# Graph network: one-hots made in every peaks and sums stage, with compare operands in PSUM

**Profiler page.** How to read it: one execution, slowest core, us unless ns; L and a number is a source line. 1 busy time by engine, 2 the same in 40 slices (tenths; PEclk the granted TensorE clock), 3 DMA queues, 4 the chain that set the end, 5 groups by cost and what they waited for, 6 DMA issues and landing times. The chain is left out here.

```text
span 8248.8 us, 151370 instructions
## 1 busy us (share of the span) xinstructions
PE 3636.9 (44%) x47504; PEld 2808.1 (34%) x47504; DVE 5612.6 (68%) x9207; ACT 1185.4 (14%) x1356; POOL 5532.2 (67%) x5224
## 2 busy tenths in 40 slices
PE   2586787766466000387755661000133333333331
PEld 0255566666456000265554560000122222222221
DVE  2256899999789998199999899962224444444442
ACT  0010000000000776000000005752101111111110
POOL 0005777778887770578877877777357777777776
PEclk9999996677788555558999985555555555555555
DMA  2113445588688996146665888964122222222221
GB/s 94 47 48 75 125 126 187 190 277 288 221 294 259 320 326 234 29 137 196 219 187 163 275 279 284 324 232 129 59 55 78 78 78 78 78 78 78 78 78 54
DMA packets 640649, 1327.74 MB, mean 161 GB/s; under 512 B 183990, under 2 KB 288988, under 8 KB 640570
## 3 DMA queue, kind: packets, MB, share of 16 engines
q1 hardware_dynamic: 343226, 912.58, 32.5%
q0 software_dynamic: 174048, 205.59, 10.7%
q10 hardware_dynamic: 123296, 208.71, 7.1%
HBM read 823.79 MB, written 502.55 MB: 161 GB/s over the span
## 5 line engine op out<-in xcount | busy, mean ns | idle before, releaser
L623 POOL DMA_INDIRECT got<-table,src_i x3232 | 3653.2, 1130 | 985.4 <-issue 985.4
L1577 POOL DMA_INDIRECT e_got<-b_table,e_index x1616 | 1549.6, 959 | 499.7 <-issue 420.3
L1614 DVE TENSOR_TENSOR e_pre<-e_a,e_got 128x256 f32<-128x256 f32 x404 | 179.3, 444 | 1122.3 <-DMA e_got<-b_table,e_index 1102.9
L1660 PE MATMUL e_tp<-ident,e_pre 128*128 128x128 f32 x808 | 277.3, 447 | 1167.2 <-DVE e_pre L1614 1167.2
L1368 DVE TENSOR_TENSOR_SCAN s_run<-s_same,msg 128x1552 f32<-128x1552 bf16 x202 | 684.1, 3387 | 15.9 <-ACT s_same L1325 8.9
L1059 PE MATMUL fp<-pp,x_t 128*128 128x98 bf16 x9696 | 540.4, 222 | 337.9 <-DVE x_t L1016 170.4
L1332 ACT ACTIVATE acc<-s_run 128x1552 f32<-128x1552 f32 x202 | 602.2, 2981 | 562.7 <-DVE s_run L1368 295.5
L1225 PE MATMUL segps<-ident,last 128*97 128x128 f32 x2 | 1.0, 498 | 1461.3 <-PEq L136 1461.3
L1059 PEld LDWEIGHTS fp<-pp,x_t 128*128 128x128 bf16 x9696 | 508.9, 107 | 369.4 <-issue 192.3
L547 POOL DMA_INDIRECT a_starts<-xn,start_i x98 | 95.6, 975 | 757.0 <-DVE xn L591 728.3
L1669 PE MATMUL e_mp<-w_sb,e_hid 64*128 64x64 f32 x3232 | 452.2, 430 | 222.5 <-ACT e_hid L1686 114.6
(11 more groups left out here) (263 smaller groups left out, 7617.5 us busy)
## 6 DMA issues: line engine op xcount, KB each, us to landing
rows<-acc SPq DMA_DIRECT2D x202, 776.0 KB
s_back<-flow SPq DMA_DIRECT2D x202, 528.0 KB
u_lo<-edge_hots SPq DMA_DIRECT2D x202, 512.0 KB, 4.6
x_ti<-lane_hots SPq DMA_DIRECT2D x202, 512.0 KB
flow<-got ACTq DMA_DIRECT2D x138, 528.0 KB, 3.6
got<-table,src_i POOLq DMA_INDIRECT x3232
row_starts<-zero ACTq DMA_DIRECT2D x202, 256.0 KB
edge_hots<-g_lo SPq DMA_DIRECT2D x101, 512.0 KB
```

Source lines behind the costliest of these rows:

```text
L623: pool.indirect_dma_start(got[:, r, t], None, table, bass.IndirectOffsetOnAxis(ap=src_i[:, b * BT + t:b * BT + t + 1], axis=0)).then_inc(g ...
L1577: pool.indirect_dma_start(got[:, u, t], None, b_table, bass.IndirectOffsetOnAxis(ap=index[:, u, t:t + 1], axis=0)).then_inc(gathered[u], 16)
```

**Old kernel.**

| what | before |
|---|---|
| time, median of 3 (lowest to highest) | 8225.61 us (8225.06 to 8230.73) |
| the profiled execution's own time | 8250.72 us |
| its span in the profile | 8248.8 us |
| TensorE (matmul) busy | 3636.9 us, 44% |
| VectorE busy | 5612.6 us, 68% |
| ScalarE busy | 1185.4 us, 14% |
| GpSimd busy | 5532.2 us, 67% |
| moved by DMA | 1327.74 MB, mean 161 GB/s |
| mean granted TensorE clock | 0.686 of full speed |

**Computes.**

```python
def _kgconv(x, src, dst, e, ...):          # twice
    x = x @ W.T + b
    x_i, x_j = x[dst], x[src]
    alpha = leaky_relu(x_i @ ai_w.T + ai_b + (x_j @ aj_w.T + aj_b) + (e @ ew_w.T + ew_b))
    m = segment_max(alpha, src)
    ex = exp(alpha - m[src])
    s = segment_sum(ex, src)
    alpha = ex / (s[src] + 1e-16)
    return relu(segment_sum(alpha * (x_j + e), dst))
h = maximum(layernorm(x), 0); x = x + two_kgconv_layers(h, edge_index, edge_attr)
h = maximum(layernorm(x), 0)
msg = relu(concat(h[dst], h[src] - h[dst]) @ W1 + b1) @ W2 + b2
return x + segment_max(msg, dst)           # 0 where a node has no edge
```

**Modification.**

- `peaks` and `sums_by_src` make `hot_lo` on VectorE in each batch, in two buffers; the DRAM tensor `edge_hots`, its store and its loads are gone.
- One operand of VectorE's compares and products moves to PSUM: the numbers 0 to 127 (`number_words`), the doubled values (`words`, filled for one batch and then for up to 32 batches at a time) and, in `messages`, the weights (`share`, likewise).
- The attribute terms of the first stage: the attributes are now the stationary side (128 by 128) and the vectors the moving side of 8 columns; all of them run ahead of the histogram, in 26 slabs of 16 column blocks, four loads in flight; ScalarE copies the result from PSUM straight into `z`, and the trip through DRAM (`term_rows`) is gone.
- In layer two 17 of 25 turns (16 before) of gathered rows are written by ScalarE's queue before the messages, and 12 (11 before) ahead of the exponential.

```diff
-KEPT_EARLY = (TURNS * 3 // 4, TURNS * 16 // 25)
-EXP_AFTER = (TURNS * 16 // 25, TURNS * 11 // 25)
+QW = W // QUARTERS
+SLAB = 16
+SLABS = -(-QW // SLAB)
+KEPT_EARLY = (TURNS * 3 // 4, TURNS * 17 // 25)
+EXP_AFTER = (TURNS * 16 // 25, TURNS * 12 // 25)
...
+                    def load(c):
+                        m = slice(c * SLAB * P, min((c + 1) * SLAB, QW) * P)
+                        act.dma_start(attr_in[:, c % RING, 0:m.stop - m.start], attr_t[:, m]).then_inc(attr_loaded[c % RING], 16)
+                    for c in range(min(RING, SLABS)):
+                        load(c)
+                    for c in range(SLABS):
+                        act.wait_ge(terms_ready, c + 1)
+                        if c + RING < SLABS:
+                            load(c + RING)
+                        if c % RING == RING - 1 or c == SLABS - 1:
+                            g = c // RING
+                            low, high = g * RING * SLAB, min((c + 1) * SLAB, QW)
+                            for k in range(2):
+                                act.activation(z[k][:, :].rearrange("p (q m) -> p q m", q=QUARTERS)[:, :, low:high],
+                                               terms_p[g % 2][:, 0:high - low, k * QUARTERS:(k + 1) * QUARTERS].rearrange("p m q -> p q m"),
+                                               ACT.Copy).then_inc(terms_copied, 1)
...
+                    def attr_terms(c):
+                        g = c // RING
+                        pe.wait_ge(attr_loaded[c % RING], 16 * (g + 1))
+                        if g > 1 and c % RING == 0:
+                            pe.wait_ge(terms_copied, 2 * (g - 1))
+                        for m in range(c * SLAB, min((c + 1) * SLAB, QW)):
+                            last = pe.matmul(terms_p[g % 2][:, m - g * RING * SLAB],
+                                             attr_in[:, c % RING, (m - c * SLAB) * P:(m - c * SLAB + 1) * P],
+                                             v_q[:, :, :].rearrange("p k q -> p (k q)"), start=True, stop=True)
+                        last.then_inc(terms_ready, 1)
...
-                    over_batches(pe, attr_terms, 0, FIRST_TURNS)
+                    for c in range(SLABS):
+                        attr_terms(c)
                     add_batch(0, 0, start=True)
                     with pe.Fori(0, TURNS // 2) as i:
                         for u in range(1, 2 * RING + 1):
                             add_batch(i * (2 * RING) + u, u % RING)
-                            if u % 2 == 0:
-                                attr_terms((i + FIRST_TURNS) * RING + u // 2, u // 2 % RING, i + (FIRST_TURNS + u // 2 // RING + 1))
...
+        def spread_some(dve, spread, words, pairs, begin, end, filled, nth):
+            dve.tensor_copy(words[:, 0:(end - begin) * 3 * BT], as_words(pairs[:, begin * BT:end * BT].rearrange("p t k a -> p (t k a)"))).then_inc(filled, 1)
+            dve.wait_ge(filled, nth)
...
# peaks
-                hot_lo = sb(f"g_lo{tag}", [P, RING, BT * P], BF16, c)
+                hot_lo = sb(f"g_lo{tag}", [P, 2, BT, P], BF16, c)
+                number_words = pb(f"g_io{tag}", [P, P // 2], F32, c)
+                numbers = number_words[:, :].bitcast(BF16)
+                words = pb(f"g_sp{tag}", [P, 2 * RING * RING * 3 * BT], F32, c)
+                spread = words[:, :].bitcast(BF16).rearrange("p (t k a) -> p t k a", k=3, a=2)
...
-                        onehot_rows(dve, hot_blk[k][:, :, :], lead_pair, b, NBE).then_inc(hot_ready, 1)
-                        if fresh:
-                            dve.wait_ge(lo_moved[r], 16 * turn)
-                            onehot_rows(dve, hot_lo[:, r].rearrange("p (t l) -> p t l", l=P), lo_pair, b, P).then_inc(lo_ready, 1)
+                        onehot_rows(dve, hot_blk[k][:, :, :], lead_pair, b, NBE, numbers).then_inc(hot_ready, 1)
+                        onehot_rows(dve, hot_lo[:, k], lo_pair, b, P, numbers).then_inc(lo_ready, 1)
                         dve.wait_ge(hot_ready, b + 1)
                         dve.tensor_scalar(hot_big[:, k], hot_blk[k][:, :, :], BIG, None, ALU.mult).then_inc(val_ready, 1)
-                        value_columns(dve, hot_val[:, k], hot_blk[k][:, :, :], parts, b).then_inc(val_ready, 1)
+                        value_columns(dve, hot_val[:, k], hot_blk[k][:, :, :], spread, b, since).then_inc(val_ready, 1)
...
# lookups
-                fp = [pb(f"fp{tag}{j}", [P, HB, P], F32, c) for j in range(4)]
+                fp = [pb(f"fp{tag}{j}", [P, HB, P // 2 * count], F32, c) for j in range(4)]
+                number_words = None if count == 2 else pb(f"x_io{tag}", [P, P // 2], F32, c)
+                numbers = iota_b if count == 2 else number_words[:, :].bitcast(BF16)
...
# sums_by_src
-                        onehot_rows(dve, hot_blk[k][:, :, :], blk_pair, b, NBE).then_inc(hot_ready, 1)
+                        onehot_rows(dve, hot_blk[k][:, :, :], blk_pair, b, NBE, numbers).then_inc(hot_ready, 1)
                         dve.wait_ge(added, b + 1)
+                        onehot_rows(dve, hot_lo[:, k], lo_pair, b, P, numbers).then_inc(lo_ready, 1)
                         dve.wait_ge(hot_ready, b + 1)
-                        value_columns(dve, hot_val[:, k], hot_blk[k][:, :, :], parts, b).then_inc(val_ready, 1)
+                        value_columns(dve, hot_val[:, k], hot_blk[k][:, :, :], spread, b, since).then_inc(val_ready, 1)
...
# messages
-                        w = weight[:, bass.ds(b * BT, BT)]
+                        w = share[:, bass.ds(b * BT - since * BT, BT)]
```

More of the change, by code:

```diff
@@ L50 @@
 QUARTERS = P // R
-SPAN = P * BT // QUARTERS
+QW = W // QUARTERS
+SLAB = 16
+SLABS = -(-QW // SLAB)
 TURNS = NBATCH // RING
-FIRST_TURNS = (TURNS + 1) // 2
 assert TURNS % 2 == 1
-KEPT_EARLY = (TURNS * 3 // 4, TURNS * 16 // 25)
-EXP_AFTER = (TURNS * 16 // 25, TURNS * 11 // 25)
+KEPT_EARLY = (TURNS * 3 // 4, TURNS * 17 // 25)
+EXP_AFTER = (TURNS * 16 // 25, TURNS * 12 // 25)
 assert TURNS - KEPT_EARLY[0] <= EXP_AFTER[1]
@@ L172, in gnn_kernel @@
         lane_hots = dram("lane_hots", [P, W * P], BF16)
-        edge_hots = dram("edge_hots", [P, W * P], BF16)
-        term_rows = dram("term_rows", [2 * QUARTERS, EP // QUARTERS], F32)
         src_i = sb("src_i", [P, W], I32)
@@ L242, in gnn_kernel @@
             v_q = sb("v_q", [P, 2, QUARTERS], F32, c)
[L243 to L246, removed]
+            attr_in = sb("attr_in", [P, RING, SLAB * P], F32, c)
+            terms_p = [pb(f"terms_p{j}", [P, RING * SLAB, 2 * QUARTERS], F32, c) for j in range(2)]
+            v_ready, terms_ready, terms_copied = (sem(f"t_{n}") for n in ("v", "re", "co"))
             attr_loaded = [sem(f"t_lo{r}") for r in range(RING)]
-            terms_out = [sem(f"t_ou{r}") for r in range(RING)]
             edges_in, small_in, made = sem("edges_in"), sem("small_in"), sem("made")
@@ L275, in _ @@
                     sp.wait_ge(zeroed, 1)
-                    sp.dma_start(a_starts.rearrange("(p t) f -> p (t f)", p=P), z[0][:, :]).then_inc(filled, 16)
+                    sp.dma_start(a_starts.rearrange("(p t) f -> p (t f)", p=P), zeros[:, :]).then_inc(filled, 16)
                     sp.dma_start(table[NP:TABLE, :], zero[:, 0:FW]).then_inc(filled, 16)
@@ L292, in _ @@
                         sp.wait_ge(dig_out[k], 16 * ((BITS + 2 - k) // 2))
[L293 to L298, removed]
@@ L351, in _ @@
                     dve.wait_ge(made, 5)
-                    dve.memset(z[0][:, :], 0.0).then_inc(zeroed, 1)
+                    dve.memset(zeros[:, :], 0.0).then_inc(zeroed, 1)
                     then(dve.tensor_scalar(ident[:, :], iota[:, :], lane[:, 0:1], None, ALU.is_equal))
@@ L377, in _ @@
                     then(dve.tensor_tensor(through[:, :], through[:, :], strad[:, :], ALU.mult))
-                    then(dve.memset(zeros[:, :], 0.0))
+                    dve.wait_ge(zeroed, 1)
                     then(dve.tensor_tensor_scan(goes_on[:, 1:W], cont[:, 1:W], zeros[:, 1:W], 1.0, ALU.mult, ALU.add))
@@ L696, in split, with onehot_rows @@
             then(dve.tensor_tensor(parts[:, 2], rest, parts[:, 1], ALU.subtract))
-        def onehot_rows(dve, out, pairs, b, width):
+        def onehot_rows(dve, out, pairs, b, width, numbers):
             half = width // 2
             return dve.tensor_tensor(out.rearrange("p t (n a) -> p t n a", a=2),
-                                     iota_b[:, 0:width].rearrange("p (n a) -> p n a", a=2).unsqueeze(1).to_broadcast([P, BT, half, 2]),
+                                     numbers[:, 0:width].rearrange("p (n a) -> p n a", a=2).unsqueeze(1).to_broadcast([P, BT, half, 2]),
                                      pairs[:, bass.ds(b * BT, BT), :].unsqueeze(2).to_broadcast([P, BT, half, 2]), ALU.is_equal)
@@ L827, in _, with as_words, value_columns @@
                     dve.wait_ge(over, n + 2)
-        def value_columns(dve, out, hot_blk, pairs, b):
+        def as_words(ap):
+            return ap.bitcast(F32)
```

(113 more changed lines are left out.)

**After the run.** Change in run time: -2.5%.

The changed kernel takes 8018.01 us (8016.99 to 8018.43, four runs) where the kernel before, run beside it, took 8226.47 us: a ratio of 0.9746, with a 95% interval of 0.9729 to 0.9762. Its profiled execution took 8018.33 us, with a span of 8016.4 us.

What follows compares the result with a forecast made beforehand. VectorE was taken to bound the kernel where the change acts, starving only at layer two's end. 285 - 110 + 20, about 195 us, and a small gain before layer one's exponential gave 8015 us, between 7925 and 8110.

Steps and rivals of the forecast that it cites:

- The first stage: Attribute terms and histogram before the layers: stage ends near 340 us instead of near 625 us, 285 us less.
- the attribute terms done by 165 us: First stage: with large loads, four in flight, the attribute terms are done by about 165 us.
- the histogram at VectorE's pace in 170 us: First stage, after the terms: histogram runs at about 1.7 us per batch, 170 us in all.
- the forecast's own rounding: First stage: terms by about 165 us and histogram of 170 us, with the stage's end put near 340 us.
- One-hots on VectorE's path: Three stages that had loaded them: 1.22 us each, adding about 105 us in layer two's peaks, some 90 in each sums.
- The copies to PSUM: Copying VectorE operands to PSUM adds about 45 us over four stages.
- Layer one: Layer one grows by about 110 us, apart from a small gain where it waits for gathers before its exponential.
- the gain at the wait before the exponential: Layer one, waiting for gathers before its exponential: a small gain, given no number.
- Layer two: Path grows by 215 us, but losing the starved tail of about 240 us leaves it 20 us shorter.
- this starved tail: End of layer two, VectorE waiting on late gathers: about 240 us, removed as gathers get in beside one-hots read from PSUM.
- The way to a slower kernel: PSUM operand halves VectorE's rate for bfloat16 products and compares: some 1250 us more, about 9270 us; chance of slower 0.08.

**Why the total came out right, and which steps did not.**

**The main cause.** The gain of 208 us comes from the first stage. With only that part of the change the kernel took 7998 us, 233 us less than before; in the traces the stage ends 228 us earlier (the norm behind it at 420.1 instead of 648.1 us). A wait for loads went with it. This is the group of the attribute terms' products in the kernel before, in which TensorE waited 243 us for the attributes:

```profile
L457 PE MATMUL terms_p<-attr_in,v_q 128*8 128x512 f32 x202 | 188.8, 1038 | 243.5 <-DMA attr_in<-in_attr_t 242.6 <-DVE v_q L362 0.9
```

In the changed kernel no such wait is left, and TensorE is busy for the whole of the terms. All the rest, one-hots made again and operands in PSUM, together made the kernel some 20 us slower. Of the two, each depends on the other:

| us | operands in SBUF | operands in PSUM |
|---|---|---|
| one-hots stored and loaded | 7998 | 7769 |
| one-hots made again | 8023 | 8018 (the change) |

All four kernels have the new first stage. The one of 7998 us has ScalarE write 16 and 11 turns of gathered rows in layer two, as before; the other three write 17 and 12.

**The first stage: right direction, 285 us forecast, 228 measured.** The forecast had the attribute terms done by 165 us and the histogram at VectorE's pace in 170 us, and gave no price for the terms' products on TensorE. The terms ended at 213 us. They began 10 us later than before (41 instead of 31 us): beside the four large loads, issued in the first 3 us, the issue of the node features took 15.6 us instead of 5.4, and the small loads that the terms need came behind it. Then 404 products (two records each) took 172 us, 0.43 us each, with TensorE busy throughout, so loads were not their limit. The histogram took 185 us, 1.83 us per batch: VectorE was busy 165 of the 185 us and TensorE 171, and VectorE waited another 16 us for it. The mis-sized terms are 48 us of terms and 15 us of histogram; the forecast's own rounding, from 335 to 340 us, took back 5 of them.

**One-hots on VectorE's path: right, a little too dear.** Forecast were about 105 us in the peaks of layer two and 90 us in each sums. Made again instead of loaded, they cost 93 us in the peaks and 83 and 84 us in the sums where the operands lie in PSUM, with everything else alike; where they lie in SBUF it was 101, 84 and 84 us. VectorE was full in those stages of the changed kernel (in layer two 430 of 435 us in the peaks, 299 of 300 us in the sums), and the instruction took 1.22 us as forecast.

**The copies to PSUM: near.** Forecast were 45 us over four stages, the peaks and sums of both layers. Against a kernel with the operands in SBUF and everything else as changed, these four took 34 us longer and the two message stages 9 us, 43 us together.

**Layer one: 110 us more and a small gain forecast, 64 us more measured.** The step that was mis-sized is the gain at the wait before the exponential, given without a number; the total of 8015 us leaves some 15 us for it, and it was 38 us. In the kernel before VectorE waited 39.7 us there, because ScalarE first had to write 65 gathered batches. The row has the sum of both layers' waits, their count and the longest, which is that of layer one:

```profile
DVE parts_c L693 <- ACT z L1185: 41.4, 2, 39.7
```

In the changed kernel ScalarE was ready, and the stretch shrank from 46.4 to 8.5 us. The operands in PSUM did that: with them back in SBUF it was 46.4 us again. The one-hots and copies of layer one came to 103 us.

**Layer two: 20 us less forecast, 45 less measured, but the reason given was not needed.** In its messages VectorE starved in the kernel before, because gathers came late: it waited 242 us for loads. The row names the load that is issued right behind that of the gathered rows:

```profile
DVE msg L1357 <- DMA s_att<-in_edge_attr: 241.8, 18, 16.3
```

The forecast said that gathers which get in more easily beside PSUM operands would end early and take away this starved tail. They do end early: the last one starts 2125 us after the layer's start instead of 2317. But with all operands back in SBUF, and one-hots still made again, the tail was gone as well, and the time was 8023 us against 8018. There the messages began 184 us later than before, because VectorE had the one-hots to make, and the last gather came 70 us earlier: 254 us together, a little more than the tail; by this sum neither would have removed it alone. So the one-hots turned the wait for gathers into work on VectorE, and the PSUM operands had no tail left to remove. Where the one-hots were streamed, the PSUM operands did what was forecast: 7769 instead of 7998 us, the tail gone (messages and what follows 745 us, not 989) and the wait before the exponential too. Each of the two is enough without the other, and the forecast had counted on one of them.

So the total, 8015 us forecast and 8018 measured, came out by luck, through errors that cancelled: the first stage saved 57 us less than forecast, but layer one cost 46 us less than its 110, 15 of which the total had already counted, and layer two saved 25 us more.

**How an operand in SBUF holds up a gather.** Timeline of the kernel before, messages of layer two; columns are start, length, engine, line, operation:

```profile
5150.95 0.94 POOL L623 DMA_INDIRECT got<-table,src_i  x1 [0.30 <-issue]
5151.87 1.23 DVE L1357 TENSOR_TENSOR msg<-s_back,z 128x1040 f32<-128x1040 f32 x1
...
5152.20 1.71 POOL L623 DMA_INDIRECT got<-table,src_i  x1 [0.31 <-issue]
5153.00 0.69 DVE L1359 TENSOR_TENSOR msg<-s_att,z 128x512 f32<-128x512 f32 x1
5153.91 0.38 DVE L1363 SCALAR_TENSOR_TENSOR msg<-s_run,cont,msg 128x97 f32<-128x97 f32 x1 [0.21 <-DVE msg L1359]
5154.21 0.94 POOL L623 DMA_INDIRECT got<-table,src_i  x1 [0.30 <-issue]
```

The same stretch of the changed kernel:

```profile
5251.44 0.94 POOL L611 DMA_INDIRECT got<-table,src_i  x1 [0.30 <-issue]
5252.12 1.22 DVE L1341 TENSOR_TENSOR msg<-s_back,s_share 128x1040 f32<-128x1040 f32 x1
...
5252.69 0.94 POOL L611 DMA_INDIRECT got<-table,src_i  x1 [0.30 <-issue]
5253.25 0.68 DVE L1343 TENSOR_TENSOR msg<-s_att,s_share 128x512 f32<-128x512 f32 x1
5253.93 0.94 POOL L611 DMA_INDIRECT got<-table,src_i  x1 [0.30 <-issue]
```

Before, a gather that falls into the two products with both inputs in SBUF takes 1.71 us and ends 0.22 us behind the second of them; afterwards every gather of the stretch takes 0.94 us. DMA engines are as busy in both (0.92 and 0.94 of the stretch), so they are not the reason. The Trainium skill, page "SBUF — State Buffer", section "SBUF: two separate sides", says that VectorE and GpSimd share a pair of ports, and that an instruction of VectorE with two SBUF inputs keeps out a GpSimd operation that reads SBUF. The trace agrees: 1.71 us beside two SBUF inputs, 0.94 us where one lies in PSUM.

Gathers per 100 us in layer two, from the counts of its gathers in windows of the traces:

| stage | before | operands in SBUF, one-hots made | operands in PSUM, one-hots streamed | the change |
|---|---|---|---|---|
| peaks | 61 | 70 | 80 | 80 |
| sums | 49 | 68 | 80 | 80 |
| messages | 70 | 70 | 78 | 78 |
| last gather, us from the layer's start | 2317 | 2247 | 2077 | 2125 |
| messages begin, us from the layer's start | 1501 | 1685 | 1527 | 1703 |

**The way to a slower kernel did not come.** That was a PSUM operand halving VectorE's rate in the 16-bit one-hots and products; the one-hot took 1215 ns instead of 1218 and the value columns 1392 instead of 1401.

**What stays open.** Within the first stage, the order of the work, the size of the loads, the turned products and the copy without the trip through DRAM were not tried apart. The change in how many turns ScalarE writes ahead of the exponential and the messages was not tried alone.

**What to carry to other kernels.**

Before an engine is given work to save transfers, see whether it is the one that sets the end of that stage: remaking the one-hots cost 249 us where nothing else held VectorE up and only 25 us where it was going to wait for gathers anyway. Where GpSimd gathers beside VectorE, one input in PSUM lets the gathers through, but it pays only where something waits for them. When several parts are changed at once and touch the same wait, run them apart: here two of them took away the same tail, and the better kernel, at 7769 us, has one of them: the operands in PSUM, without the one-hots made again.

**What was not expected of the hardware.**

With operands in SBUF the number of gathers in the sums follows VectorE's instructions in whole steps. One gather got in per batch before (105 in 215 us, at 2.1 us per batch), and two in the longer batch with the one-hot (197 in 290 us, at 2.9 us), so a busier VectorE let more gathers through. The loads of one-hots were gone there as well, but with operands in PSUM they made no difference: 80 gathers per 100 us with them, at 300 GB/s of traffic, and without them.

The granted TensorE clock in the sums of layer two was 0.89 of full speed before and 0.50 after (1.00 is 2.4 GHz and 0.50 is 1.2 GHz; a figure between is a mean over the stretch). It did not fall there: in both kernels the sums began at 0.50, after TensorE had waited 30 us. Before, TensorE ran its first 32 products without a pause, in 4.2 us; in the 10 us behind them the clock was 1.00, and 0.91 over the rest of the stage. In the changed kernel TensorE waited 0.77 us for VectorE after each batch's 2.16 us of products, and the clock stayed at 0.50. That cost nothing, since VectorE was busy 298.75 of 300 us.
